# Two graph attention layers and a routed layer on one core: seven tiles' destination terms fetched ahead of each layer's barrier, and the second layer's sums and transposes a step earlier

## The edit

The batches of tiles whose terms are handled together begin with four tiles and then three, where they began with two, two and three. The destination terms of these seven tiles are fetched ahead of the barrier at the start of each layer, from a small DRAM copy (`att_start`) that is stored with the first part of the attention terms; the buffers of the terms now live through both stages, and share their place with one that the edge counts use. The fills of several buffers move from GpSimd to VectorE. In layer two, TensorE's list has its own-row sums, transposes and message sums one tile further ahead of the products, behind the second product of a step, and the lists of the other engines follow suit. ScalarE loads its function table at the start of layer one.

```diff
-BATCHES = [(0, 2), (2, 2), (4, 3), (7, 3), (10, 4), (14, 5), (19, 7)] + ...
+BATCHES = [(0, 4), (4, 3), (7, 3), (10, 4), (14, 5), (19, 7)] + ...
+EARLY_BATCHES = 2
+EARLY_TILES = BATCHES[EARLY_BATCHES][0]
...
-            if b < 3:
-                return ((-6, -5, -4, -3), (-4, -3, -2, -1), (-1, 0, 1, 1))[b][stage]
-            return BATCHES[b][0] - 6 + stage
+            return BATCHES[b][0] - 6 - n + stage
...
 # SyncE, att_store
+                if part == 0:
+                    sp.dma_start(att_start[n].rearrange("(t p) a -> p t a", p=P), att[n][:, 0:EARLY_TILES, :]).then_inc(att_first, 16)
...
 # GpSimd
+            def early_dst(n):
+                pool.wait_ge(att_first, 16 * (n + 1))
+                for t in range(EARLY_TILES):
+                    att_of(n, t, dst_ok, dst_att, att_start[n], start_end)
+
+            pool.wait_ge(hot_used, COUNT_STEPS)
+            pool.memset(src_att, 0.0)
+            pool.memset(dst_att, 0.0)
+            pool.drain()
+            early_dst(0)
             pool.drain().then_inc(phase, 1)
             pool.wait_ge(phase, 5)
-            pool.memset(src_att[:], 0.0)
-            pool.memset(dst_att[:], 0.0)
-            pool.memset(same[:], 0.0)
-            pool.memset(m_att[:], 0.0)
-            pool.memset(half_neg[:], -0.5)
-            pool.iota(iota_wide[:], ...)
...
                 for t in range(4):
-                    att_of(t, src_ok, src_att)
-                    att_of(t, dst_ok, dst_att)
+                    att_of(n, t, src_ok, src_att, att_rows[n], nodes_end)
                 if n == 0:
-                    pool.memset(near_h[:], 0.0)
-                    pool.memset(near_q[:], 0.0)
-                    pool.memset(x_plus[:], 0.0)
-                    pool.drain()
+                    pool.wait_ge(buffers_cleared, 1)
                 rows_of(0)
                 rows_of(1)
                 done = 4
-                for i in range(-2, NT + 1):
-                    upto = min(i + 14, 3 * i + 12) + 1
+                for i in range(-2 - n, NT + 1):
+                    upto = min(i + 14 + n, 3 * (i + n) + 12) + 1
...
-                        att_of(t, dst_ok, dst_att)
+                        if t >= EARLY_TILES:
+                            att_of(n, t, dst_ok, dst_att, att_rows[n], nodes_end)
                     done = max(done, upto)
-                    rows_of(i + 4)
+                    rows_of(i + 4 + n)
+                if n == 0:
+                    early_dst(1)
...
 # TensorE
-                for i in range(-6, NT + 3):
+                for i in range(-6 - n, NT + 3):
                     product(i, 0)
                     if n == 0:
                         product(i, 1)
-                    turn(i + 1)
-                    if n == 1:
-                        own_sums(i + 2)
+                        turn(i + 1)
...
                     product(i, 2 - n)
-                    sums(i + 2)
+                    if n == 1:
+                        own_sums(i + 3)
+                        turn(i + 2)
+                    sums(i + 2 + n)
                     if n == 0:
                         own_sums(i + 2)
...
 # VectorE, after the barrier: memsets of near_h, near_q, same, m_att, half_neg, x_plus, and iota_wide from iota
...
-                for i in range(-6, NT + 4):
+                for i in range(-6 - n, NT + 4):
                     copy_out(i - 1, 2)
                     residual(i - 1, 1)
-                    if n == 0:
-                        own_shares(i + 1)
-                    gather(i + 1)
+                    if n == 1:
+                        low(i + 1)
+                    own_shares(i + 1 + n)
+                    gather(i + 1 + n)
                     spread_of(i - 1)
                     copy_out(i, 0)
                     residual(i, 0)
-                    low_messages(i + 2)
+                    low_messages(i + 2 + n)
                     copy_out(i, 1)
-                    low(i + 1)
-                    if n == 1:
-                        own_shares(i + 2)
+                    if n == 0:
+                        low(i + 1)
...
 # ScalarE
-                    messages(i + 2)
-                    high(i + 1)
+                    if n == 1:
+                        high(i + 1)
+                    messages(i + 2 + n)
+                    if n == 0:
+                        high(i + 1)
```

More of the change, by code:

```diff
@@ L45 @@
 SLOTS = 4
-BATCHES = [(0, 2), (2, 2), (4, 3), (7, 3), (10, 4), (14, 5), (19, 7)] + [(t, min(8, NT - t)) for t in range(26, NT, 8)]
+BATCHES = [(0, 4), (4, 3), (7, 3), (10, 4), (14, 5), (19, 7)] + [(t, min(8, NT - t)) for t in range(26, NT, 8)]
 LISTS = [(t, min(8, NT - t)) for t in range(0, NT, 8)]
@@ L122, in gnn_ffn_kernel @@
         att_rows = [dram(f"att_rows{n}", (NPAD, ATT)) for n in (1, 2)]
+        att_start = [dram(f"att_start{n}", (EARLY_TILES * P, ATT)) for n in (1, 2)]
         hot_rows = dram("hot_rows", (NT, P, 3 * P))
@@ L171, in gnn_ffn_kernel @@
         half_step = sbw("half_step", [P, 1])
+        att_pair = sbw("att_pair", [P, 2 * 2 * 2 * BATCH_MOST * ATT])
+        src_att, dst_att = (att_pair[:, a:a + 4 * BATCH_MOST * ATT].rearrange("p (s c t a) -> p s c t a", s=2, c=2, a=ATT)
+                            for a in (0, 4 * BATCH_MOST * ATT))
+        hot_lo = att_pair[:, 0:PER_STEP * P].bitcast(BF16).rearrange("p (u n) -> p u n", n=P)
         ix_got = [sem("ix_got0"), sem("ix_got1")]
@@ L193, in gnn_ffn_kernel @@
         fcb_wide = stage[:, 2, 0:D]
-        att_rows_in = sbe("att_rows_in", [2 * KH + KD, P])
         prod = sbe("prod", [P, H])
+        att_rows_in = prod[0:2 * KH + KD, 0:P]
         wa_f = sbe("wa_f", [P, KH, 2 * HEADS])
@@ L203, in gnn_ffn_kernel @@
         before_me = sbe("before_me", [P, 1])
-        hot_lo = sbe("hot_lo", [P, 2 * PER_STEP, P], BF16)
         hot_hi = sbe("hot_hi", [P, 2 * PER_STEP, 2 * TT], BF16)
@@ L270, in gnn_ffn_kernel @@
         att_stored = sem("att_stored")
+        att_first = sem("att_first")
         early.close()
@@ L280, in gnn_ffn_kernel @@
         half_mask = sbg("half_mask", [P, HEADS])
-        src_att = sbg("src_att", [P, 2, 2, BATCH_MOST, ATT])
-        dst_att = sbg("dst_att", [P, 2, 2, BATCH_MOST, ATT])
         edge_terms = sbg("edge_terms", [P, 4, 2, CHAINS])
@@ L352, in gnn_ffn_kernel @@
         small_in = sem("small_in")
+        buffers_cleared = sem("buffers_cleared")
         rows_made = sem("rows_made")
@@ L538, in by_node @@
         def by_node(n, t):
-            return bank((1, (2 * t + 1) % 3)[n])[:, 512 - 2 * HEADS:512]
+            return bank((1, 2 * t % 3)[n])[:, 512 - 2 * HEADS:512]
         def result_of(t):
@@ L570, in loads_in_slot, with stage_of, batches_at @@
             return nth_tile(n, t) // 2 + 1
-        def stage_of(b, stage):
-            if b < 3:
-                return ((-6, -5, -4, -3), (-4, -3, -2, -1), (-1, 0, 1, 1))[b][stage]
-            return BATCHES[b][0] - 6 + stage
-        def batches_at(i):
-            return [(b, stage) for b in range(len(BATCHES)) for stage in range(4) if stage_of(b, stage) == i]
+        def stage_of(n, b, stage):
+            return BATCHES[b][0] - 6 - n + stage
+        def batches_at(n, i):
+            return [(b, stage) for b in range(len(BATCHES)) for stage in range(4) if stage_of(n, b, stage) == i]
         def chained(a, m):
@@ L766, in gat_layer @@
                         masks(i + 2)
[L767 to L770, removed]
+                    else:
+                        masks(i + 4)
+                    if i >= -1 - n:
+                        own_rows(i + 3 + n)
                     store(i - 1)
@@ L861, in _, with fetch @@
                 pool.tensor_tensor(to_lo, staged(n, w), to_hi.bitcast(F32), ALU.subtract)
+            nodes_end = pool.to_reg(NPAD - 1)
+            halves_end = pool.to_reg(2 * NPAD - 1)
+            start_end = pool.to_reg(EARLY_TILES * P - 1)
+            def fetch(to, rows_of, index, end, got):
+                pool.indirect_dma_start(out=to, out_offset=None, in_=rows_of,
+                                        in_offset=bass.IndirectOffsetOnAxis(ap=index, axis=0),
+                                        bounds_check=end, oob_is_err=False).then_inc(got, 16)
@@ new lines, in att_of @@
+            def att_of(n, t, index, to, rows_of, end):
+                if not 0 <= t < NT:
+                    return
+                b = batch_of(t)
+                g, j = nth_batch(n, b), t - BATCHES[b][0]
+                if j == 0:
+                    if n == 0:
+                        pool.wait_ge(index_ready, (t + BATCHES[b][1] - 1) // 8 + 1)
+                    if g >= 2:
+                        pool.wait_ge(terms_packed, g - 1)
+                fetch(to[:, g % 2, 0, j, :], rows_of, index[:, 0, t, :], end, att_got[g % 2])
+                fetch(to[0:C1, g % 2, 1, j, :], rows_of, index[0:C1, 1, t, :], end, att_got[g % 2])
@@ L865, in _ @@
-            pool.memset(dst_att[:], 0.0)
-            pool.memset(same[:], 0.0)
-            pool.memset(m_att[:], 0.0)
```

(44 more changed lines are left out.)

## The program it belongs to

```python
def gat_conv(x, src, dst, W, att_src, att_dst, bias):
    h = (x @ W).reshape(N, HEADS, HID)               # 4 heads of 256
    a_src = jnp.sum(h * att_src, axis=-1)
    a_dst = jnp.sum(h * att_dst, axis=-1)
    e = jax.nn.leaky_relu(a_src[src] + a_dst[dst], NEG_SLOPE)
    m = jax.ops.segment_max(e, dst, num_segments=N)
    e = jnp.exp(e - m[dst])
    s = jax.ops.segment_sum(e, dst, num_segments=N)
    alpha = e / (s[dst] + 1e-16)
    msg = alpha[:, :, None] * h[src]
    out = jax.ops.segment_sum(msg, dst, num_segments=N)
    return out.reshape(N, HEADS * HID) + bias

h = jax.nn.relu(gat_conv(_layernorm(x), src, dst, W1, att_src1, att_dst1, b1))
h = jax.nn.relu(gat_conv(h, src, dst, W2, att_src2, att_dst2, b2))
x = x + h @ fcW + fcb
x = x + _L0_ffn_ref(_layernorm(x)[None], gate_w, experts)[0]   # Sinkhorn routing, 8 experts
```

## The kernel as it stood

| what | value |
|---|---|
| median of 3 runs | 3118.62 us (3114.39 to 3121.16) |
| the profiled execution, its own time | 3116.13 us |
| its span in the profile | 3114.2 us |
| TensorE (PE) busy | 2737.7 us, 88% |
| VectorE (DVE) busy | 2170.6 us, 70% |
| ScalarE (ACT) busy | 1116.9 us, 36% |
| GpSimd (POOL) busy | 1440.1 us, 46% |
| chain that ended last, PE / DVE / issue / POOL | 63% / 16% / 6% / 6% |

### Profiler output for the unedited kernel

The page is one execution under the profiler, slowest core; times in us unless marked ns, Lnnn a source line. Parts: engine busy times, 40 slices in busy tenths (PEclk is TensorE's granted clock), DMA queues, the critical chain, the costliest instruction groups (busy, mean ns, idle before and its releaser), DMA issues.

```text
span 3114.2 us, 52107 instructions
## 1 busy us (share of the span) xinstructions
PE 2737.7 (88%) x18192; PEld 2592.8 (83%) x18193; DVE 2170.6 (70%) x5445; ACT 1116.9 (36%) x2044; POOL 1440.1 (46%) x1434
## 2 busy tenths in 40 slices
PE   8999999489999999999999559899999995118998
PEld 8999999389999999999999458899999994117776
DVE  6887786467666666666666358788888885886662
ACT  2222222233333333333333135555556553102333
POOL 6760122574444444444311376666666621006776
PEclk9999999699999999999999779999999997558999
DMA  3343454244445444444453135666666665006887
GB/s 114 123 131 128 138 155 129 90 117 115 138 123 139 120 138 117 130 125 134 121 139 113 58 109 182 200 212 213 212 207 219 212 215 184 0 0 121 144 145 132
DMA packets 242575, 431.35 MB, mean 139 GB/s; under 512 B 98311, under 2 KB 118807, under 8 KB 242305
## 3 DMA queue, kind: packets, MB, share of 16 engines
q1 hardware_dynamic: 161904, 292.64, 29.3%
q0 software_dynamic: 80400, 135.28, 19.5%
HBM read 305.86 MB, written 161.36 MB: 150 GB/s over the span
## 4 chain that ended last, share of the span: by engine, by line
PE 63%; DVE 16%; issue 6%; POOL 6%; DVEq 5%; DMA 2%; ACT 1%; POOLq 1%; SPq 0%; ACTq 0%
PE ps L1310 10%; PE ps L1312 9%; PE ps L1311 9%; PE ps L1337 4%; PE ps L1273 3%; PE ps L1275 3%; PE ps L1274 3%; PE ps L1324 3%; PE ps L1325 3%; PE ps L1326 3%; PE ps L1351 2%; PE ps L1352 2%; PE ps L1350 2%; POOL dst_att L876 2%; POOL src_att L876 2%
## 5 line engine op out<-in xcount | busy, mean ns | idle before, releaser
L1310 PE MATMUL ps<-w_hi,act_hi 128*128 128x344 f32 x1896 | 620.2, 327 | 0.0
L1312 PE MATMUL ps<-w_hi,act_lo 128*128 128x344 f32 x1896 | 606.0, 320 | 0.0
L1311 PE MATMUL ps<-w_lo,act_hi 128*128 128x344 f32 x1896 | 605.5, 319 | 0.0
L876 POOL DMA_INDIRECT near_h<-h_rows,src_ok x158 | 161.2, 1020 | 617.6 <-DVEq L1903 588.8
L876 POOL DMA_INDIRECT src_att<-att_rows,src_ok x316 | 306.5, 970 | 163.5 <-issue 95.8
L1089 ACT ACTIVATE act_hi<-ps 128x1024 fp32r<-128x1024 f32 x158 | 161.5, 1022 | 611.4 <-PE ps L1337 611.3
L876 POOL DMA_INDIRECT dst_att<-att_rows,dst_ok x316 | 334.5, 1059 | 92.5 <-issue 92.5
L1324 PE MATMUL ps<-fc_hi,act_hi 128*128 128x256 f32 (+1 forms) x1264 | 367.9, 291 | 0.0
L1325 PE MATMUL ps<-fc_lo,act_hi 128*128 128x256 f32 (+1 forms) x1264 | 367.6, 291 | 0.0
L1326 PE MATMUL ps<-fc_hi,act_lo 128*128 128x256 f32 (+1 forms) x1264 | 366.2, 290 | 0.0
L1310 PEld LDWEIGHTS ps<-w_hi,act_hi 128*128 128x128 f32 x1896 | 357.8, 189 | 1.5
(11 more groups left out here) (392 smaller groups left out, 6081.1 us busy)
## 6 DMA issues: line engine op xcount, KB each, us to landing
own<-h_rows SPq DMA_DIRECT2D x158, 512.0 KB, 4.3
h_rows<-h_out SPq DMA_DIRECT2D x79, 512.0 KB, 2.9
h_rows<-result SPq DMA_DIRECT2D x79, 512.0 KB, 5.2
x_in<-in_x_dram SPq DMA_DIRECT2D x78, 256.0 KB
x_plus<-in_x_dram SPq DMA_DIRECT2D x78, 256.0 KB, 4.3
hot_rows<-hots_of SPq DMA_DIRECT2D x79, 192.0 KB, 1.9
hots_of<-hot_rows SPq DMA_DIRECT2D x79, 192.0 KB
out_dram<-result SPq DMA_DIRECT2D x40, 256.0 KB, 3.9
```

What stands on the lines that cost most here:

```text
L876: pool.indirect_dma_start(out=to, out_offset=None, in_=rows_of, in_offset=bass.IndirectOffsetOnAxis(ap=index, axis=0), bounds_check=end, o ...
L1310: pe.matmul(cols, act_hi[:, g % 2, a], w2_hi[:, k, w], start=(k == 0), stop=False)
L1311: pe.matmul(cols, act_hi[:, g % 2, a], w2_lo[:, k, w], start=False, stop=False)
L1312: mm = pe.matmul(cols, act_lo[:, g % 2, a], w2_hi[:, k, w], start=False, stop=(k == KH - 1))
```

## A guess before measuring

GpSimd's indirect fetches were taken to bound each attention layer's start, TensorE the rest; 24 + 8 + 30 + 13 = 75 us gained gives 3044 us, between 3005 and 3085 us.

## Timing with the edit

Faster: a run takes 0.96% less time than it did.

The changed kernel takes 3087.96 us (median of 4, 3086.0 to 3089.4) where the kernel before takes 3117.91 us beside it: a ratio of 0.9904, with a 95% interval of 0.9889 to 0.9920. That is 30 us less. The forecast was 3044 us, with a range from 3005 to 3085 us, so the direction held and the size did not: 30 us came of the 75 forecast.

What follows compares the result with a forecast made beforehand.

Steps and rivals of the forecast that it cites:

- Layer one's start, 24 us forecast: Before layer one's barrier: destination fetches fit into GpSimd's 39.27 us wait and fills go to VectorE; 24 us gained.
- Layer two's start, 8 us forecast: Fetches hide at layer one's end, but sums running further ahead cost another tile's fetches; 8 of 18 us gained.
- That charge: At layer two's start, the last held-up product waits for one more tile's fetches, about 9 us.
- Layer two's steady part, 30 us for the covered waits: Two products between sum and transpose cover VectorE's gather; 30 of TensorE's 44.7 us of waits gained.
- the 43 us forecast for the order and the clock: Layer two's steady part: 30 us from covered transpose waits plus 13 us from a granted clock nearer 1.00.
- The clock, 13 us forecast: Layer two: without TensorE's gaps the granted clock rises from 0.96 towards 1.00; 13 of a possible 23 us gained.
- the next limit: Layer two: VectorE, busy 487.58 of 600 us, limits next and keeps the rest of the clock's possible 23 us.
- the late messages in the batch steps: VectorE's new order delays messages, about 1.5 us on each of 79 tiles, 119 us, ending at 3160 us; slower 0.05.

## Looking back

### Why the prediction had the direction right and the size wrong

**The main cause of what was measured.** The change took the kernel from 3117.91 to 3087.96 us. The gain of 30 us is that of the 14 destination fetches moved ahead of each layer's barrier: with these alone put back the kernel took 3114.78 us beside 3113.55 us for the kernel before, a ratio of 1.0002 where the change has 0.9904. The fills and the larger first batches gave 5.8 us more in layer one, about what the new order of layer two seems to have cost. The new order of layer two gave nothing: with it alone put back the kernel took 3077.48 us, a ratio of 0.9888. It gave nothing because ScalarE's normalisation of the output came to stand between two steps of VectorE; with this one call moved a step later and the rest of the change kept the kernel took 3050.62 us, a ratio of 0.9801.

**Layer one's start, 24 us forecast: 20.8 us measured; the mechanism held.** The prediction said that GpSimd's fetches set the start, that 14 of them fit into its 39 us of idle time ahead of the barrier, and that the fills would go too. They fit, with 20.03 us to spare, and the stretch from the first fetch behind the barrier to tile 8 became 21.5 us shorter (175.3 to 153.8). Of this 15.7 us are the fetches' and 5.8 us that of the fills and batches, by the run with the fetches put back. The barrier itself let GpSimd go 2.9 us later in the profiled execution (562.86 to 565.72), which took back the 2.1 us of fills ahead of the first fetch. In the profiles of the five other executions with the early fetches the first fetch behind the barrier begins between 561.32 and 564.39 us, and their tile 8 is 21.3 to 24.5 us earlier than before, so the 20.8 us lie at the low end of a spread of the first stage.

**Layer two's start, 8 us forecast: 12.0 us measured.** The prediction took 18 us for the fetches and gave 10 back, since sums a step further ahead would hold the products up for another tile's fetches. That charge is the term that was mis-sized: the stretch from layer one's last tile to tile 8 lasted 168.0 us with the new order and 166.9 us with the old one, so it cost about 1 us. What most likely kept the gain under 18 us in both layers is a limit that the prediction did not see: two buffers for source rows. With the stream shortened, GpSimd came to the third pair of rows too early and waited 6.59 us in layer one and 6.82 us in layer two until VectorE had freed a buffer. In layer one this pair is fetched 29.4 us after the first fetch behind the barrier, and 41.4 us with the fetches put back behind it, without a wait: 12 us earlier, and not the 18 us that 14 fetches take. No kernel with a third buffer was run, so this share is read from the trace and not tested.

The row of such a fetch is GpSimd's own time and not that of the transfer: in layer two the last source fetch of the first batch starts at 1740.38 us and ends at 1741.30 us, and VectorE, released by that transfer, begins only at 1742.68 us. The Trainium skill's "Perfetto Trace Analysis", in the section "DMA Instruction — SWDGE (GPSIMD)", says that the end which the profiler shows for a DMA issued from GpSimd is the end of the making of descriptors and not of the transfer. The trace agrees with that order of events. Taking such a row away gave GpSimd its time back: 14 of them were worth 15.7 and 12.3 us.

**Layer two's steady part, 30 us for the covered waits: nothing; this is the step that failed.** The prediction read 44.7 us of TensorE's waits between sums and transposes and took 30 of them as gain once two products lay in between. Those waits went, to nothing, and on the rows of the matmuls the 39.0 us of waiting came back as 30.1 us at the second product and 9.9 us at the sums. But tiles 8 to 78 lasted 689.2 us where they had lasted 687.3. The prediction had followed the engine that waits and not the ring that sets the pace. In the new order VectorE's step begins with the low half, which needs ScalarE's high half; ScalarE's list has the normalisation of the last pair just ahead of it; and the normalisation needs scales that VectorE makes near the end of its step. In every second step 1.52 us of normalisation and 1.00 us of high half lie almost bare: VectorE is idle for 2.09 us in one such step and for 69.5 us in all from 1900 to 2600 us, 62.3 of them in these steps, where it had waited for a high half once before the change, for 1.5 us. TensorE, held by VectorE's shares, then waited 30.1 us at its second product. Two runs tell cause from symptom. With the shares read ahead of the low half on VectorE, TensorE's wait at that product fell to 0.9 us and the time was 3081.94 us, its ratio of 0.9896 the full change's within the intervals. With the normalisation a step later, VectorE's wait fell to 34.2 us and tiles 8 to 78 took 657.4 us, 31.8 us less: of the 43 us forecast for the order and the clock three quarters came once one call in another engine's list had moved. Layer two's end, for which the prediction had no term, took 2.5 us longer.

**The clock, 13 us forecast: none as time; this term failed with the step.** The granted clock in layer two did rise, from 0.95 before to 0.98 from 1890 to 2500 us, and the longest wait of a matmul in the layer's steady part fell from 3.4 to 2.6 us. But VectorE and ScalarE set the pace, and TensorE, busy 569.00 of 610 us where it had been busy 573.45, was no sooner done. With the normalisation a step later the granted clock was 1.00 and 4421 matmuls fell into the window in place of 4210; how much of the 31.8 us the clock gave there is not separated. The clock was lowest where TensorE was starved: from 1740 to 1760 us, at the start of layer two, TensorE is busy 3.30 of 20 us at a granted clock of 0.50, the lower level of 1.2 GHz. The Trainium skill's "TensorE: Matmul & The Clock Gate", Part 1, says that the throttled state is the default and that activity releases it. The trace agrees, with 0.50 there and 0.98 in the steady part.

**The forecast of the limit.** The prediction named VectorE as the next limit and the late messages in the batch steps, 1.5 us on each tile, as the way to a slower kernel. VectorE was in the ring that set the pace, but not through its own load: it was busy 491.62 of 610 us after, 497.37 before, and idle for another engine. The slower kernel did not come, and the pace was lost at the low half and not at the messages.

**What stays open.** Whether the new order costs 5 to 8 us against the old one or nothing: 0.9904 and 0.9914 against 0.9888, with intervals that overlap. And why the later normalisation costs 54 to 61 us when the old order is kept (3138.35 us, a ratio of 1.0060, against 0.9888 with the old order alone): in its trace VectorE waits 37.0 us for loads of x, which stand in one list behind the stores of the normalised tiles, and TensorE's own-row sums wait 42.1 us for something that the profile does not name, but nothing was run that isolates either. A third buffer for source rows, and the four-tile batches without the fills, were not run.

### What to carry to other kernels

When work is moved ahead to cover a wait of the busiest engine, write down the new head of each engine's step and follow it back through every list that it now hangs on: if an engine's first instruction needs something that another engine makes only after this one's last, the two steps are in series, and the covered wait comes back under another name. A wait in the profile is worth its time only if the engine behind it has time to spare; the test is cheap, remove that one wait and see whether the total moves or the wait does. And where a stream of fetches on GpSimd sets the start of a stage, count its instructions: 14 of them moved into a wait for a barrier gave 15.7 and 12.3 us here, less than their 18 us once GpSimd ran out of buffers for the rows.

### What the runs showed of the hardware

Indirect fetches follow each other on GpSimd at about 1.28 us, nearly whatever they fetch: around layer one's start after the change 128 rows of 36 bytes took 0.99 to 1.09 us, 32 such rows 0.92 to 0.96 us, and 128 rows of 4096 bytes (`near_h`) 1.00 to 1.01 us, each with 0.30 us between. Here it was the number of instructions that counted, and hardly the rows or the bytes. And the granted clock rose by 0.03 from 1890 to 2500 us with no time gained in layer two's steady part (687.3 to 689.2 us), so a better clock in a profile is no evidence that a change pays.
